# Finer first steps in the opening and shorter last steps in a fused attention and feed-forward kernel

## The edit

- The first batch's layer-norm roots are taken in two steps of two tiles, and the normalisation stands ahead of the low part of the first weight block on DVE.
- The second half (k = 1) of the first quad's weights is split in two slices on ACT and DVE: columns 0 to 255 (the first pair of heads) first, the rest later. On DVE the low part of the first block is sliced likewise.
- The first quad's projection goes by pair: columns 0 to 255 of all four tiles, then columns 256 to 511; squares, sums and maxima follow by pair.
- The scaling of a first tile waits for the square of the second pair's columns too. 14 idle transposes instead of 20 stand ahead of the first real ones.
- In the last batch two k-steps (four matmuls) of the second output tile stand ahead of the last k-step of the first; GpSimd normalises and adds the first output tile; for the other three DVE subtracts the mean beside the root and one instruction multiplies by the root and adds the residual; the store goes in three parts instead of two.

```diff
-    for t0, t1 in ((0, NT - 1), (NT - 1, NT)):
-        q.wait_ge("x2", NT * (B - 1) + t1)
+    for t0, t1 in ((0, 2), (2, 3), (3, 4)):
+        q.wait_ge("x2p", 1)
+        q.wait_ge("x2", NT * (B - 1) + t1 - 1)
...
     def norm_root(b):
-        q.wait_ge("ve", b + 1)
+        q.wait_ge("ve", b + 2)
...
+    def first_norm_root(t):
+        q.wait_ge("ve", t // 2 + 1)
+        e.tensor_tensor(M.rd[:, t:t + 2], M.ve[:, t:t + 2], M.half[:, 0:2], ALU.pow).then_inc(S["rd"])
...
-        if pair == 0:
-            q.wait_ge("ssum", u + 2)
-            e.tensor_scalar_max(M.ss[:, u:u + 2, :], M.ss[:, u:u + 2, :], TINY).then_inc(S["smax"], 2)
-        q.wait_ge("smax", u + 2)
+        q.wait_ge("ssum" if pair else "ssuma", u + 2)
+        e.tensor_scalar_max(ss, ss, TINY).then_inc(S["smax" if pair else "smaxa"], 2)
+        q.wait_ge("smax" if pair else "smaxa", u + 2)
...
     def ln1b(b, t):
-        q.wait_ge("rd", b + 1)
+        q.wait_ge("rd", b + 2 if b else t // 2 + 1)
...
+    def first_norm():
+        q.wait_ge("rd4", B)
+        e.tensor_scalar(M.yf[:, 0, :], M.yf[:, 0, :], M.mv2[:, 0, 0:1], M.rd2[:, 0:1], ALU.subtract, ALU.mult
+                        ).then_inc(S["yn4p"])
+    def first_add():
+        x = M.xv[:, (B - 1) % 2, 0, :]
+        q.wait_ge(f"x1{(B - 1) % 2}", 16 * ((B - 1) // 2 + 1))
+        q.wait_ge("yn4p", 1)
+        e.tensor_tensor(x, x, M.yf[:, 0, :], ALU.add).then_inc(S["x2p"])
     def store(b):
...
-    norm_root(0)
+    for t in (0, 2):
+        first_norm_root(t)
...
+        if t == 0:
+            first_norm()
+        elif t == 1:
+            first_add()
...
-    q.wait_ge("last", 32)
+    q.wait_ge("last", 48)
...
+    def first_split(rest):
+        cols = slice(256, 768) if rest else slice(0, 256)
+        q.wait_ge("wld1", 16)
+        e.activation(M.wh[:, 0, 1, cols], M.stage[1][:, cols], ACT.Copy).then_inc(S["wh" if rest else "wha"])
...
+    def first_square(u, pair):
+        half, cols = slice(256 * (u % 2), 256 * (u % 2) + 256), slice(256 * pair, 256 * pair + 256)
+        q.wait_ge("qk" if pair else "qka", u + 1)
+        if u < 2:
+            q.wait_ge("ssuma", (u + 3) * pair)
+        else:
+            q.wait_ge("ssum" if pair else "ssuma", u - 1)
+        e.activation(M.sq[:, half], qk_bank(M, u)[:, cols], ACT.Square).then_inc(S["sq" if pair else "sqa"])
...
-    split_w(1)
+    first_split(0)
...
-    square(0)
-    square(1)
+    first_split(1)
+    for t in range(NT):
+        first_square(t, 0)
...
-    square(2)
-    square(3)
-    split_w(3)
+    for t in range(NT):
+        first_square(t, 1)
+        if t == 1:
+            split_w(3)
...
-        if t == NT - 1:
+        if b == 0 and t % 2:
+            q.wait_ge("ln1b", t + 1)
+            e.tensor_scalar_add(M.ve[:, t - 1:t + 1], M.mv[:, t - 1:t + 1, 1], EPS).then_inc(S["ve"])
+        elif b and t == NT - 1:
...
     def ln1b(b, t):
-        q.wait_ge("rd", b + 1)
+        q.wait_ge("rd", b + 2 if b else t // 2 + 1)
...
+    def first_split(n, rest):
+        cols = slice(256, 768) if rest else slice(0, 256)
+        if rest or n == 0:
+            q.wait_ge("wh", WPOS[n])
+        else:
+            q.wait_ge("wha", 1)
+        e.tensor_tensor(M.wl[:, 0, n, cols], M.stage[n][:, cols], M.wh[:, 0, n, cols].bitcast(f32),
+                        ALU.subtract).then_inc(S["wl" if rest else "wla"])
...
+    def first_sums(u, pair):
+        half, own = slice(256 * (u % 2), 256 * (u % 2) + 256), slice(4 * pair, 4 * pair + 4)
+        q.wait_ge("sq" if pair else "sqa", u + 1)
+        e.reduce_sum(M.ss[:, u, own], M.sq[:, half].rearrange("p (h d) -> p h d", d=DH), AX.X
+                     ).then_inc(S["ssum" if pair else "ssuma"])
...
+        q.wait_ge("sq", t + 1)
...
+    def last_centre(t):
+        q.wait_ge("ln4b", NT * (B - 1) + t + 1)
+        e.tensor_scalar(M.yf[:, t, :], M.yf[:, t, :], M.mv2[:, t, 0:1], 1.0, ALU.subtract, ALU.mult
+                        ).then_inc(S["yn4"])
+    def last_add(t):
+        x = M.xv[:, (B - 1) % 2, t, :]
+        q.wait_ge(f"x1{(B - 1) % 2}", 16 * ((B - 1) // 2 + 1))
+        q.wait_ge("yn4", NT * (B - 1) + t)
+        q.wait_ge("rd4", B + t)
+        e.scalar_tensor_tensor(out=x, in0=M.yf[:, t, :], scalar=M.rd2[:, t:t + 1], in1=x, op0=ALU.mult, op1=ALU.add
+                               ).then_inc(S["x2"])
...
-    split_w(0)
...
-    split_w(1)
+    first_split(0, 0)
+    first_split(1, 0)
...
+    first_split(0, 1)
+    first_sums(0, 0)
+    first_sums(1, 0)
+    first_split(1, 1)
...
-    head_sums(0)
-    head_sums(1)
+    first_sums(2, 0)
+    first_sums(3, 0)
...
-    head_sums(2)
-    head_sums(3)
+    first_sums(0, 1)
+    first_sums(1, 1)
...
+    first_sums(2, 1)
+    first_sums(3, 1)
...
-    finish4(B - 1, 0)
-    for t in range(1, NT):
+    for t in range(NT):
...
-        finish4b(B - 1, t - 1)
-    finish4b(B - 1, NT - 1)
+        if t == 2:
+            last_add(1)
+        if t:
+            last_centre(t)
+    last_add(2)
+    last_add(3)
...
+    def project_half(t, k, c0, c1, ps):
+        xs = slice(t * 128, (t + 1) * 128)
+        for n, (l, r) in enumerate(((M.xh, M.wh), (M.xl, M.wh), (M.xh, M.wl))):
+            d = e.matmul(ps, l[:, k, xs], r[:, 0, k, c0:c1], start=k == 0 and n == 0, stop=k == 1 and n == 2,
+                         skip_group_check=True)
+        return d
...
     def qk_tile(u):
...
-        if u >= NT - 1:
+        if u >= NT:
...
+        if u < NT:
+            q.wait_ge("sqa", u + 1)
+            for k in range(2):
+                q.wait_ge("wh", WPOS[k])
+                q.wait_ge("wl", WPOS[k])
+                d = project_half(t, k, 256, 512, qk_bank(M, u)[:, 256:512])
+            d.then_inc(S["qk"])
+            return
...
+    def first_tiles(u):
+        for t in (u, u + 1):
+            if t == NT - 1:
+                wait_bank(q, ("qk", t))
+        for k in range(2):
+            q.wait_ge("xh", k + 1)
+            q.wait_ge("xl", k + 1)
+            q.wait_ge("wha" if k else "wh", 1)
+            q.wait_ge("wla", k + 1)
+            for t in (u, u + 1):
+                d = project_half(t, k, 0, 256, qk_bank(M, t)[:, 0:256])
+                if k:
+                    d.then_inc(S["qka"])
...
     def last_tiles(b, rounded):
...
-        for t in range(NT):
-            ts = slice(t * 128, (t + 1) * 128)
-            ps = last_bank(M, b, t)
-            for k in range(KH):
-                q.wait_ge("hl", hcount(b, 2, k))
-                if t == 0 and k == 0:
-                    q.wait_ge("yb", 2 * NQ)
-                    q.wait_ge("ev", NG)
-                    q.wait_ge("wy", NT * b)
-                q.wait_ge(f"f{F5 + k // 4}", 16)
-                w = M.f5[:, k, :].bitcast(to)
-                e.matmul(ps, M.hh[src][:, k, ts].bitcast(to), w, start=k == 0, stop=False)
-                d = e.matmul(ps, M.hl[src][:, k, ts].bitcast(to), w, start=False, stop=k == KH - 1)
-            d.then_inc(S["w3"])
+        order = [(t, k) for t in range(NT) for k in range(KH)]
+        if b == B - 1:
+            order.insert(KH + 1, order.pop(KH - 1))
+        q.wait_ge("yb", 2 * NQ)
+        q.wait_ge("ev", NG)
+        q.wait_ge("wy", NT * b)
+        for t, k in order:
+            ts, ps = slice(t * 128, (t + 1) * 128), last_bank(M, b, t)
+            q.wait_ge("hl", hcount(b, 2, k))
+            q.wait_ge(f"f{F5 + k // 4}", 16)
+            w = M.f5[:, k, :].bitcast(to)
+            e.matmul(ps, M.hh[src][:, k, ts].bitcast(to), w, start=k == 0, stop=False)
+            d = e.matmul(ps, M.hl[src][:, k, ts].bitcast(to), w, start=False, stop=k == KH - 1)
+            if k == KH - 1:
+                d.then_inc(S["w3"])
...
-    turn_idle(20)
+    turn_idle(14)
...
+    first_tiles(0)
+    first_tiles(2)
```

## What the kernel has to compute

```
def attn(x, w_q, w_kv, w_out, b_out, scale):
    q = heads(x @ w_q);  k, v = split(x @ w_kv)
    q = l2norm(q) * exp(scale);  k = l2norm(k)          # per row and head
    attn = softmax(einsum('bhid,bhjd->bhij', q, k))
    return merge(einsum('bhij,bhjd->bhid', attn, v)) @ w_out + b_out

def ffn(x, ...):                                        # w are ternary, s scale each output column
    h = silu(tlin(x, w1_w, w1_s)) * tlin(x, w2_w, w2_s) # 256 -> 1024
    h = gelu(tlin(h, h1_w, h1_s));  h = gelu(tlin(h, h2_w, h2_s))
    return tlin(h, w3_w, w3_s)                          # 1024 -> 256

x = x + layernorm(attn(layernorm(x)))
x = x + layernorm(ffn(layernorm(x)))
```

## Baseline

| | |
|---|---|
| time, median of 3 runs | 1706.24 us (1705.73 to 1706.93) |
| profiled execution, its own time | 1706.31 us |
| its span | 1704.5 us |
| PE busy | 1683.5 us (99%), 8608 matmuls |
| DVE busy | 1186.8 us (70%) |
| ACT busy | 1015.0 us (60%) |
| POOL busy | 504.7 us (30%) |
| granted TensorE clock | 0.999 of full |

### Profiler output for the unedited kernel

The page is one execution under the profiler, slowest core; times in us unless marked ns, Lnnn a source line. Parts: engine busy times, 40 slices in busy tenths (PEclk is TensorE's granted clock), DMA queues, the critical chain, the costliest instruction groups (busy, mean ns, idle before and its releaser), DMA issues.

```text
span 1704.5 us, 24688 instructions
## 1 busy us (share of the span) xinstructions
PE 1683.5 (99%) x8608; PEld 1423.3 (84%) x8608; DVE 1186.8 (70%) x2026; ACT 1015.0 (60%) x1350; POOL 504.7 (30%) x563
## 2 busy tenths in 40 slices
PE   8999999999999999999999999999999999999998
PEld 6888888888888888888888887888888888888887
DVE  6888878888878888888887876455455454545454
ACT  5977877877877877877877776141413132323231
POOL 4544444544544544544544440000000000000000
PEclk9999999999999999999999999999999999999999
DMA  5556555555545555545556654300000000000000
GB/s 156 136 126 160 134 130 147 136 131 144 136 127 147 136 132 143 137 129 145 137 131 167 145 132 132 148 13 25 1 25 1 25 1 26 1 25 1 25 1 25
DMA packets 76700, 162.75 MB, mean 95 GB/s; under 512 B 28256, under 2 KB 28640, under 8 KB 76576
## 3 DMA queue, kind: packets, MB, share of 16 engines
q1 hardware_dynamic: 67216, 127.98, 30.5%
q10 hardware_dynamic: 8352, 29.50, 5.3%
q0 software_dynamic: 1008, 3.67, 0.5%
HBM read 68.97 MB, written 20.19 MB: 52 GB/s over the span
## 4 chain that ended last, share of the span: by engine, by line
PE 92%; issue 2%; POOL 2%; DMA 1%; ACT 1%; DVE 1%; SPq 0%; POOLq 0%; ACTq 0%; DVEq 0%
PE bank L1158 19%; PE bank L1083 14%; PE pair L1236 14%; PE pair L1235 14%; PE pair L1140 6%; PE pair L1139 6%; PE bank L1172 5%; PE pair L1225 3%; PE pair L1226 3%; PE bank L1114 3%; PE bank L1252 2%; PE bank L1253 2%; DMA Dp<-work 1%; POOL rs L425 1%; PE bank L1075 1%
## 5 line engine op out<-in xcount | busy, mean ns | idle before, releaser
L1236 PE MATMUL pair<-hl,f 128*128 128x512 f32 x1024 | 398.4, 389 | 0.0
L1235 PE MATMUL pair<-hh,f 128*128 128x512 f32 x1024 | 398.4, 389 | 0.0
L572 ACT ACTIVATE P<-pair,sh 128x1024 f32<-128x1024 f32 x256 | 286.1, 1117 | 144.6 <-PE pair L1140 137.3
L798 DVE TENSOR_TENSOR Pl<-P,Ph 128x1024 fp32r<-128x1024 f32 x256 | 316.0, 1235 | 73.0 <-ACT Ph L577 71.2
L1158 PE MATMUL bank<-Ph,V 128*128 128x512 f32 x1024 | 362.8, 395 | 4.0 <-ACT work L583 2.4
L623 ACT ACTIVATE hr<-pair,ct 128x512 f32<-128x512 f32 x128 | 88.3, 690 | 360.1 <-PE pair L1236 360.1
L1083 PE MATMUL bank<-w,xh 128*128 128x512 f32 (+1 forms) x1016 | 281.2, 339 | 1.3 <-DVE qk L769 1.2
L577 ACT ACTIVATE Ph<-P 128x1024 fp32r<-128x1024 f32 x256 | 271.7, 1061 | 8.1
L1158 PEld LDWEIGHTS bank<-Ph,V 128*128 128x128 f32 x1024 | 192.4, 188 | 51.3 <-issue 3.1
L425 POOL TENSOR_TENSOR rs<-ss,half 128x8 f32<-128x8 f32 x124 | 231.4, 1866 | 10.4
L1235 PEld LDWEIGHTS pair<-hh,f 128*128 128x128 f32 x1024 | 192.2, 188 | 40.0 <-issue 0.2
(11 more groups left out here) (126 smaller groups left out, 2731.7 us busy)
## 6 DMA issues: line engine op xcount, KB each, us to landing
stack<-turned SPq DMA_DIRECT2D x127, 384.0 KB, 5.9
stack<-turned SPq DMA_DIRECT2D x127, 256.0 KB, 5.7
work<-rows SPq DMA_DIRECT2D x128, 128.0 KB, 3.0
raw<-in_h ACTq DMA_DIRECT2D x16, 512.0 KB, 6.2
xr<-in_h ACTq DMA_DIRECT2D x16, 512.0 KB, 5.0
f<-raw ACTq DMA_DIRECT2D x12, 512.0 KB, 5.5
f<-raw SPq DMA_DIRECT2D x10, 512.0 KB, 9.2
xr<-in_x SPq DMA_DIRECT2D x8, 512.0 KB, 9.0
```

Of the source, the lines that this page charges most:

```text
L572: e.activation(M.P[:, i % 2, :], M.SB[i % 2][:, :], ACT.Exp, bias=M.sh[:, h:h + 1]).then_inc(S["exp"])
L798: e.tensor_tensor(M.Pl[:, u % 4, :], M.P[:, u % 2, :], M.Ph[:, u % 4, :].bitcast(f32), ALU.subtract).then_inc(S["pl"])
L1235: e.matmul(ps, w, M.hh[src][:, k, :].bitcast(to), start=k == 0, stop=False)
L1236: d = e.matmul(ps, w, M.hl[src][:, k, :].bitcast(to), start=False, stop=k == KH - 1)
```

## Timing with the edit

The kernel needs nearly the same time, 0.33% less.

| | before | after |
|---|---|---|
| time, median of 9 runs each | 1706.24 us (1704.94 to 1707.26) | 1701.20 us (1700.00 to 1702.89) |
| ratio to before | | 0.9967, 95% interval 0.9959 to 0.9975 |
| profiled execution, its own time | 1706.31 us | 1701.96 us |
| its span | 1704.5 us | 1700.2 us |
| PE busy, matmuls | 1683.5 us, 8608 | 1680.4 us, 8626 |

What follows compares the result with a forecast made beforehand. TensorE, nearly always busy between its waits in the opening and behind its last matmul, was taken as the bound: what it starts earlier, it ends earlier. 1706.24 - 3.9 (opening) - 0.4 (end) = 1701.9 us, range 1700.4 to 1704.0.

Steps and rivals of the forecast that it cites:

- the opening: Kernel start up to the first scores: x and the first query and key roots come earlier; minus 3.9 us.
- The first scores: End of the opening: they should start at 22.2 us instead of 26.14.
- an earlier start of the projections: Opening: x about 1.7 us earlier, only a 256-column weight slice before its split; projections at 10.3, not 12.59; minus 2.3 us.
- the first roots: Opening: columns 0 to 255 first; second pow at 16.4, not 20.92, no 1.80 us wait before first pair's transposes; minus 1.6 us.
- the last six idle transposes: Opening, ahead of the projections: they end at about 10.3 us and the projections start at 10.3.
- The end: Behind TensorE's last matmul and in its wait for the last hidden block: minus 0.4 us in all.
- The matmuls that fill TensorE's wait for the last hidden block: End of the kernel: matmuls of the second tile fill this wait, worth 0.1 to 0.2 us.
- a third store queued ahead of the last: End of the kernel: the added store may take 0.2 us back.
- the root beside the centring: End: the last tile's root (0.64 us) overlaps the centring, taking the 0.41 us normalisation off the path.
- The rival: 32 to 48 us: nearly full DVE turns the gain into TensorE waits over a microsecond each; about 1710 us; slower 0.05.

## Looking back

### Why the prediction was right, and where its terms were off

The prediction was 1701.9 us with a range of 1700.4 to 1704.0; 1701.2 us was measured, and the direction and size hold (5.0 us faster by the medians; 4.3 were forecast). Point by point:

- **The main cause is the opening.** The prediction said that TensorE's work there can start earlier and that nothing behind it gives the gain back. With the new opening alone the kernel took 1702.25 us against 1707.09, 4.8 us less; with the new last steps alone 1706.03. The first scores moved from 26.14 to 21.70 us (from 25.36, by another execution of the same opening); 22.2 was forecast.
- **The two causes in the opening do not simply add up, as the prediction had it.** It gave 2.3 us to an earlier start of the projections, from an x that is normalised earlier, and 1.6 us to the first roots, from taking the columns by pair of heads. First scores came at 25.36 us with neither, at 24.55 with the early x alone (whole weight blocks, no pair order), at 23.43 with the sliced weights and the pair order alone, and at 21.70 with both. These are gains of 0.8, 1.9 and 3.7 us. With the early x alone the projections start only at 11.2 us, and in that trace the whole second weight block is split ahead of x on both ACT and DVE. With the slices and the pair order the early x gets through (10.14), the first roots start before all 512 columns are done, and the wait of 1.8 us ahead of the transposes is gone. No run separates the slices from the pair order. The prediction's sum was near because it counted the slice under the earlier start.
- **What holds the start of the projections was misread.** The prediction had the last six idle transposes end at about 10.3 us and the projections follow them at once. They ended at 9.77 us, and TensorE waited 0.37 us more, for the split of x.
- **Part of the forecast 2.3 us for the start of the projections was luck of the trace of before.** That trace had the first projection at 12.59 us, which the prediction took as fixed; another execution of the same opening had it at 11.99. Of these 0.60 us, 0.19 came from an earlier landing of the first weight block. The rest came from TensorE's early half rate, which lasted to 12 us in one execution and to about 9.8 us in the other. The half rate also held back the first projection itself, so that the first scores differ by 0.78 us. Against the luckier execution the start gained 1.85 us (11.99 to 10.14), not 2.3; the rest of the opening's 3.7 us, 1.8, came from the roots and the wait behind them, for which 1.6 had been forecast.
- **The end was sized too small: 0.4 us forecast, 1.04 to 1.08 measured.** Two terms were off. The matmuls that fill TensorE's wait for the last hidden block were put at 0.1 to 0.2 us; they gave 0.48 us (the first matmul of the last output tiles starts 3.22 us earlier than before, the last one 3.70). And 0.2 us was set aside for a third store queued ahead of the last; from the last addition to the end of the span took 3.11 us before (1701.39 to 1704.5) and 3.00 after (1697.20 to 1700.2), so it cost nothing. The way from the last matmul's start to the end of the span became 0.60 us shorter, where the prediction had 0.41 from the root beside the centring and took the store's 0.2 off again.
- **The rival, a shifted and nearly full DVE from 32 to 48 us that turns the gain into waits, did not come.** The nearly full stretch moved ahead: DVE is busy 7.73 of 8 us from 40 to 48 us before, and 7.95 of 8 us from 32 to 40 us after. TensorE is busy 6.84 of 8 us from 32 to 40 us and 6.76 of 8 us from 40 to 48 us in both kernels, and a softmax step near 105 us still starts 4.41 us earlier.
- **What one profiled pair shows is not the time.** The spans differ by 4.3 us, though opening and end gave 5.5 in those traces. The trace after has a single stand of 1.45 us at 931 us, where TensorE waited ahead of scores, and the trace before has none there. What ended it is a late load of the stacked queries and keys: issued at 918.52 us, it took 12.8 us and landed 0.1 us before TensorE went on; the same load took 9.9 us before. One other execution, of the kernel with the early x alone, stood 1.56 us at the same step, again until 0.1 us behind such a landing (issued at 920.74 us, 12.9 us). The other six traces show no such wait there. In two of them the work also came earlier (the new opening alone, and the sliced weights and pair order without the early x), and there this load took 7.0 and 7.4 us, so the earlier work alone does not bring the late landing on. Why the load takes longer in some executions stays open.

From the first scores to the last layers the distance to before changed by up to 1.6 us either way from execution to execution, so half a microsecond is told from the traces' own stretches, not from the times.

### What to carry to other kernels

Where an engine is busy 99% of the span, look at its first and last 25 us. Here the waits taken away there moved the work behind them, and the 3.7 us of the opening arrived in the time (4.8 us by the medians with the new opening alone, 3.1 to 6.7 by the interval). Shorten such a start along the whole chain at once: what stands in the queue of the next engine decided here how much of an earlier input got through (0.8 us from the early x alone, 1.7 on top of the sliced weights and the pair order). For an end of some steps of 0.4 us, put whatever does not need the slow root beside it, and read the gain from a stretch of the trace (1.04 us) when the times cannot tell it (ratio interval 0.9983 to 1.0002). Before a row of the opening is taken as fixed, see it in a second execution (12.59 and 11.99 us here).

### What the runs showed of the hardware

- TensorE's rise to full rate in the opening is not at a fixed time. With 128-column transposes from 3.7 us on, their spacing fell from 0.21 to 0.11 us at about 9.8 us in one execution and not before 12 us in another of the same opening; with 14 transposes and earlier x it fell between 8.3 and 10.1 us in five executions, at 9.2 and 10.1 in two of the same kernel. The rows' clock column showed 1.00 all the while, so the rate is read from the spacing. The Trainium skill (TensorE: Matmul & The Clock Gate, What's actually happening) says that this point varies between runs of one kernel, by 0.5 us either way. The two executions of the same opening agree that it varies, but they lie over 2 us apart, and the measurement decides.
- One wait of 1.8 us was followed by a granted clock of 0.70 and 0.50 (1.2 GHz) from 22 to 26 us in one execution and by 1.00 in another of the same kernel, on another chip; it cost about 1.2 us. In two traces with the opening of before the same wait was followed by 1.00. A mean granted clock of 0.998 or less stands in 28 of 64 runs of kernels with this wait and in 4 of 34 runs of kernels without it or with it filled by idle transposes. That the wait is the cause is not shown.
- A load of 256 KB that usually lands in 5.7 us (median of its kind) took 9.9 us in one execution and 12.8 and 12.9 us in two others at the same step, and there TensorE stood 1.45 and 1.56 us for it.
